# Two matrix layers on a graph batch: the last group reordered, and W2's weights laid out anew

**Profile.** The page is one execution under the profiler, slowest core; times in us unless marked ns, Lnnn a source line. Parts: engine busy times, 40 slices in busy tenths (PEclk is TensorE's granted clock), DMA queues, the critical chain, the costliest instruction groups (busy, mean ns, idle before and its releaser), DMA issues. The chain is left out here.

```text
span 406.6 us, 8038 instructions
## 1 busy us (share of the span) xinstructions
PE 394.6 (97%) x2696; PEld 357.6 (88%) x2696; DVE 336.5 (83%) x1098; ACT 283.5 (70%) x499; POOL 218.0 (54%) x200
## 2 busy tenths in 40 slices
PE   7999999999999999999999999999999999999893
PEld 6889989999898999989899998989999898999681
DVE  3477898897979889798988979798897979887875
ACT  3549575868859586885958678595868859584672
POOL 1835456565555656555565655556565555644122
PEclk9999999999999999999999999999999999999999
DMA  8821407140441615044161513416160441411102
GB/s 258 307 74 42 167 3 207 54 171 37 96 165 54 206 54 184 24 110 151 54 206 55 164 44 93 168 54 206 54 183 25 97 164 54 155 54 27 52 1 104
DMA packets 19489, 44.50 MB, mean 109 GB/s; under 512 B 4340, under 2 KB 4468, under 8 KB 19444
## 3 DMA queue, kind: packets, MB, share of 16 engines
q1 hardware_dynamic: 19016, 43.20, 32.4%
q10 hardware_dynamic: 432, 0.79, 0.5%
HBM read 35.56 MB, written 8.42 MB: 108 GB/s over the span
## 5 line engine op out<-in xcount | busy, mean ns | idle before, releaser
L271 PE MATMUL ps<-w_hi,h_lo 128*128 128x258 f32 x256 | 74.0, 289 | 0.0
L271 PE MATMUL ps<-w_hi,h_hi 128*128 128x258 f32 x256 | 73.0, 285 | 0.0
L271 PE MATMUL ps<-w_lo,h_hi 128*128 128x258 f32 x256 | 72.3, 282 | 0.0
L999 POOL TENSOR_TENSOR q<-sq 128x512 f32<-128x512 f32 x31 | 43.2, 1395 | 41.2 <-ACT sq L520 41.2
L271 PE MATMUL ps<-zt_hi,w_lo 128*128 128x512 f32 x128 | 53.6, 419 | 0.0
L513 ACT ACTIVATE h<-ps,vec_cols 128x512 f32<-128x512 f32 x64 | 43.8, 685 | 13.1 <-PE ps L271 11.4
L988 POOL TENSOR_TENSOR u_lo<-u,u_hi 128x512 fp32r<-128x512 f32 x28 | 36.2, 1291 | 29.4 <-ACT u_hi L527 24.9
L271 PE MATMUL ps<-zt_hi,w_hi 128*128 128x512 f32 x128 | 50.7, 396 | 0.0
L271 PE MATMUL ps<-zt_lo,w_hi 128*128 128x512 f32 x128 | 50.5, 395 | 0.0
L543 ACT ACTIVATE x<-r,nmr,rstd 128x256 f32<-128x256 f32 x64 | 33.3, 591 | 23.2 <-DVE nmr L722 23.2
L271 PEld LDWEIGHTS ps<-w_lo,h_hi 128*128 128x128 f32 x256 | 48.8, 191 | 0.0
(11 more groups left out here) (132 smaller groups left out, 1110.9 us busy)
## 6 DMA issues: line engine op xcount, KB each, us to landing
xt_in<-in_xt SPq DMA_DIRECT2D x16, 512.0 KB, 7.5
x_in<-in_x SPq DMA_DIRECT2D x16, 512.0 KB, 7.1
out_x<-y SPq DMA_DIRECT2D x15, 512.0 KB, 2.6
at_in<-in_adj_t SPq DMA_DIRECT2D x16, 256.0 KB, 5.2
a_in<-in_adj SPq DMA_DIRECT2D x16, 256.0 KB, 5.4
mask_in<-in_nodemask SPq DMA_DIRECT2D x16, 256.0 KB, 6.0
dn_rows<-dn_dram SPq DMA_DIRECT2D x16, 256.0 KB, 4.7
f<-in_w_t SPq DMA_DIRECT2D x2, 512.0 KB, 9.1
```

The source lines that it names most:

```text
L271: mm = nc.tensor.matmul(o, w[a], m[b], start=first and j == 0, stop=last and j == 2)
L999: Q.tensor_tensor(q1[:, half, :], sq[:, 2 * half, :], sq[:, 2 * half + 1, :], ALU.add).then_inc(s["q1_ready"], 1)
```

**Timings so far.**

| | before |
|---|---|
| time, median of 3 | 408.18 us |
| the profiled execution's own time | 408.4 us |
| its span | 406.6 us |
| TensorE busy | 394.6 us (97%) |
| VectorE busy | 336.5 us (83%) |
| ScalarE busy | 283.5 us (70%) |
| GpSimd busy | 218.0 us (54%) |
| TensorE's granted clock, mean | 0.998 |

**Task.**

```python
# layer 0: attention-like weight per node, then a residual layer norm
w = (x @ Wq * (adj @ (x @ Wk * mask))).sum(-1) * mask / 16
x = layernorm(x + softmax(w)[:, :, None] * (x @ Wv))
# layer 1: two hypergraph convolutions around a relu and a layer norm
conv(x, W, b) = Dn * (H @ (Be * (H.T @ (x @ W.T)))) + b     # H = (adj != 0)
h = layer_norm(relu(conv(x, W1, b1)), gamma, beta)           # 512 hidden features
x = layernorm(x + (conv(h, W2, b2) + x))
```

**Modification.** The last group's order is changed on all engines, W2's high part gets rows of 384 elements (258 of them used) and its low part rows of 256, so that the product with the low part has 256 columns, and unused tiles of 16, 104 and 24 elements are put between others.

```diff
+    W2ROW = D + P
-        w2_hi, w2_lo = sb("w2_hi", [P, HC, W2N], F32R), sb("w2_lo", [P, HC, W2N], F32R)
+        w2_hi, w2_lo = sb("w2_hi", [P, HC, W2ROW], F32R), sb("w2_lo", [P, HC, D], F32R)
+        sb("spacer_x", [P, 16])
...
+        sb("spacer_z", [P, 104])
         zt_hi, zt_lo = sb("zt_hi", [P, DC, GN], F32R), sb("zt_lo", [P, DC, GN], F32R)
...
         u0 = sb("u0", [P, GR, W2N])
+        sb("spacer_u", [P, 24])
...
+        ps_last_zt = ps[:, 2:4, :]
...
-            store_half(Group(0, NG - 1), HALVES[0], s["y_ready"], (NG - 1) * GR + 2)
-            store_half(Group(0, NG - 1), HALVES[1], s["y2_ready"], 2)
+            store_one(Group(0, NG - 1), 2, s["y2_ready"], 1)
+            store_one(Group(0, NG - 1), 3, s["y2_ready"], 2)
...
             def split_product(o, w, m, first, last, low=None):
                 for j, (a, b) in enumerate(((1, 0), (0, 1), (0, 0))):
-                    mm = nc.tensor.matmul(o, w[a], m[b], start=first and j == 0, stop=last and j == 2)
+                    mm = nc.tensor.matmul(o if low is None or b == 0 else low, w[a], m[b], start=first and j == 0,
+                                          stop=last and j == 2)
...
-            def z_product(g):
+            def z_product(g, o=ps_zt):
                 pe.wait_ge(s["gp_ready"], g.n + 1)
-                wait(pe, s["u0_ready"], g.n * GR)
+                if g.n < NG - 1:
+                    wait(pe, s["u0_ready"], g.n * GR)
...
             def w1_product(g, hcs):
                 for hc in hcs:
-                    if hc == 2:
+                    if hc == 2 and g.n < NG - 1:
                         wait(pe, s["f_ready"], g.n * GR)
...
             def w2_last(g):
                 for hc in range(HC):
-                    if hc == HC - 1:
-                        pe.wait_ge(s["h_ready"], g.n * HC + HC)
-                        q_transposes(g, ps_last_q)
                     pe.wait_ge(s["h_lo_ready"], g.n * HC + hc + 1)
                     for k in range(GR):
+                        if hc == HC - 1 and k == 2:
+                            pe.wait_ge(s["h_ready"], g.n * HC + HC)
+                            q_transposes(g, ps_last_q)
...
             # TensorE, step of group 14: q's transposes ahead of the last hc of W2's fourth block
-                q_transposes(g, ps_q)
-                w2_product(g, 3)
+                if not early:
+                    q_transposes(g, ps_q)
+                w2_product(g, 3, early)
...
-            z_product(end)
+            z_product(end, ps_last_zt)
...
             # ScalarE, the last group
-            zt_high(end)
-            final_norm(Group(0, NG - 3))
+            zt_high(end, ps_last_zt)
             for hc in range(HC):
                 hidden(end, hc)
                 if hc % 2:
                     squares(end, hc // 2)
+            final_norm(Group(0, NG - 3))
             u_copy(end, ALL, LAST_BANK)
             final_norm(Group(0, NG - 2))
             final_norm(end, HALVES[0], ps_end)
+            act.wait_ge(s["y_ready"], (NG - 1) * GR + 2)
+            act.dma_start(out[end.n, :, 0:2, :], y[:, end.par, 0:2]).then_inc(stored[end.par], 16)
...
             # VectorE, step of group 14
-                final_stats(last)
-                final_aggregate(last)
-                square_sums(g, ps_q)
+                final_stats(last, HALVES[0])
+                for ks in HALVES:
+                    square_sums(g, ps_q, ks)
+                    hidden_stats(g, ks)
...
             # VectorE, the last group
-            hidden_stats(Group(0, NG - 2))
-            final_bias(Group(0, NG - 3))
-            u_rows(Group(0, NG - 2))
-            zt_low(end)
+            for ks in HALVES:
+                u_rows(Group(0, NG - 2), ks)
+            zt_low(end, ps_last_zt)
             base_rows(Group(0, NG - 2))
             final_sum(Group(0, NG - 2), ALL, ps_v, Group(0, NG - 4))
             hidden_low(end, 0)
+            final_stats(Group(0, NG - 3), HALVES[1])
+            final_aggregate(Group(0, NG - 3))
             hidden_low(end, 1)
-            final_stats(Group(0, NG - 2))
             hidden_low(end, 2)
-            final_aggregate(Group(0, NG - 2))
             hidden_low(end, 3)
             square_last(end)
-            square_sums(end, ps_last_q)
+            final_bias(Group(0, NG - 3))
             base_rows(end)
+            final_stats(Group(0, NG - 2))
+            final_aggregate(Group(0, NG - 2))
             final_bias(Group(0, NG - 2))
             for ks in HALVES:
+                square_sums(end, ps_last_q, ks)
                 hidden_stats(end, ks)
             for ks in HALVES:
                 u_rows(end, ks, Group(0, NG - 2))
-            for ks in HALVES:
-                final_stats_last(end, ks)
-                final_aggregate(end, ks)
+            final_stats_last(end, HALVES[0])
+            final_means(end, HALVES[0])
+            final_stats_last(end, HALVES[1])
+            final_variances(end, HALVES[0])
+            final_means(end, HALVES[1])
+            final_variances(end, HALVES[1])
...
             # GpSimd, step of group 14 (late) and what follows it
                 square_pair(g, 1)
+                if late:
+                    x1_rstd(n)
+                    pool.wait_ge(s["nmr1_ready"], n.n + 1)
                 square_blocks(g)
-                x1_rstd(n)
                 if late:
-                    final_rstd(last)
+                    for ks in HALVES:
+                        hidden_rstd(g, ks)
+                else:
+                    x1_rstd(n)
...
-            hidden_rstd(Group(0, NG - 2))
+            final_rstd(Group(0, NG - 3))
             pool.wait_ge(s["u_ready"], (NG - 1) * GR)
             square_pair(end, 0)
             final_rstd(Group(0, NG - 2))
```

More of the change, by code:

```diff
@@ L227, in store, with store_one @@
                     stored[g.par], 16)
-            def store_half(g, ks, sem, count):
+            def store_one(g, k, sem, count):
                 sp.wait_ge(sem, count)
-                sp.dma_start(out[g.n, :, ks[0]:ks[-1] + 1, :], y[:, g.par, ks[0]:ks[-1] + 1]).then_inc(
-                    stored[g.par], 16)
+                sp.dma_start(out[g.n, :, k:k + 1, :], y[:, g.par, k:k + 1]).then_inc(stored[g.par], 16)
             first = Group(0, 0)
@@ L260, in _, with split_product @@
             store(Group(0, NG - 2))
-            store_half(Group(0, NG - 1), HALVES[0], s["y_ready"], (NG - 1) * GR + 2)
-            store_half(Group(0, NG - 1), HALVES[1], s["y2_ready"], 2)
+            store_one(Group(0, NG - 1), 2, s["y2_ready"], 1)
+            store_one(Group(0, NG - 1), 3, s["y2_ready"], 2)
             sp.wait_ge(stored[0], 16 * (NG // 2))
-            sp.wait_ge(stored[1], 16 * (NG // 2 + len(HALVES) - 1))
+            sp.wait_ge(stored[1], 16 * (NG // 2 + 2))
         @block.tensor
         def _(pe):
-            def split_product(o, w, m, first, last):
+            def split_product(o, w, m, first, last, low=None):
                 for j, (a, b) in enumerate(((1, 0), (0, 1), (0, 0))):
-                    mm = nc.tensor.matmul(o, w[a], m[b], start=first and j == 0, stop=last and j == 2)
+                    mm = nc.tensor.matmul(o if low is None or b == 0 else low, w[a], m[b], start=first and j == 0,
+                                          stop=last and j == 2)
                 return mm
@@ L359, in z_product @@
                     for c in range(DC):
-                        mm = nc.tensor.matmul(ps_zt[:, c, k * N:(k + 1) * N], x1[:, g.par, k, c * P:(c + 1) * P],
+                        mm = nc.tensor.matmul(o[:, c, k * N:(k + 1) * N], x1[:, g.par, k, c * P:(c + 1) * P],
                                               gp[:, g.par, k, :], start=True, stop=True)
@@ L379, in w1_product, with w2_product @@
                     mm.then_inc(s["w1_done"], 1)
-            def w2_product(g, k):
+            def w2_product(g, k, split=False):
                 if k >= 2:
@@ L384, in w2_product @@
                 for hc in range(HC):
+                    if split and hc == HC - 1:
+                        q_transposes(g, ps_q)
                     if k == 0:
@@ L388, in w2_product @@
                                        (h_hi[:, hc, k * N:(k + 1) * N], h_lo[:, hc, k * N:(k + 1) * N]),
-                                       (w2_hi[:, hc, :], w2_lo[:, hc, :]), hc == 0, hc == HC - 1)
+                                       (w2_hi[:, hc, 0:W2N], w2_lo[:, hc, :]), hc == 0, hc == HC - 1,
+                                       ps[:, W2_BANK[k], 0:D])
                 mm.then_inc(s["w2_done"], 1)
@@ L401, in w2_last @@
                 for hc in range(HC):
-                    if hc == HC - 1:
-                        pe.wait_ge(s["h_ready"], g.n * HC + HC)
-                        q_transposes(g, ps_last_q)
                     pe.wait_ge(s["h_lo_ready"], g.n * HC + hc + 1)
                     for k in range(GR):
+                        if hc == HC - 1 and k == 2:
```

(34 more changed lines are left out.)

**Outcome.** The kernel needs nearly the same time, 0.24% more.

The changed kernel takes 409.17 us (median of 22 runs, 408.51 to 409.85) against 408.19 us before (22 runs in the same sets): a ratio of 1.0024, with an interval of 1.0017 to 1.0030. It is slower by 1.0 us, where 1.5 us faster was forecast. The spans of the two profiled executions differ by 1.3 us, 407.9 against 406.6; the changed one took 409.65 us, half a microsecond over its median, so its trace shows the loss a little larger than it usually is.

What follows compares the result with a forecast made beforehand. TensorE was taken to bound the groups, and a chain through VectorE, GpSimd and TensorE both ends of the last group. Forecast: 408.2 - 2.1 (steady part) + 0.6 (last group) = 406.7 us, range 404.7 to 408.8.

Steps and rivals of the forecast that it cites:

- The loss between q and u: Last group, VectorE between last q and hidden_stats: group G-1's final_stats, aggregate and root round trip added, 2.3 us later against W1's start.
- W1 1.4 us earlier: Last group's first stage: unstretched ve brings x1 about 0.9 us earlier, u by halves another 0.5, so W1 starts 1.4 earlier.
- The length of the last c2: End of the last group on TensorE: the prediction gave no term for a change in c2's length.
- The pace of the steady part: Every group, W2's 768 matmuls on TensorE: columns' 0.2 us plus 1.9 from falling to about wv's pace, 2.1 us saved.
- a chance of 405 us: Possible better case: W1 speeds up too, giving 405 us; no separate chance stated.
- the 2.5 ns a matmul: Steady part: each of W2's 768 matmuls 2.5 ns shorter from row length and tile places, saving 1.9 us.
- 0.2 us for two columns fewer in a third of W2: Steady part: two columns fewer in a third of W2's matmuls save about 0.2 us in all.
- 0.3 us from the interleaved final statistics: End of the last group: interleaved final statistics take 0.3 us off the 2.3 us loss.
- 0.1 from smaller stores: End of the kernel: smaller stores take 0.1 us off the 2.3 us loss.
- the reordering of the last group: Last group: the later second stage against 1.4 us gained ahead leaves the kernel's end 0.5 to 0.6 us worse.
- The prediction's strongest other side: W2's pace unmoved, only the columns' 0.2 us gained, VectorE's chain costing 2.3 against 1.4 gained: 408.9 us; no separate chance stated.

**Why the prediction was wrong.**

The prediction was 406.7 us, and faster by over 0.2% as the likeliest outcome. The kernel came out 1.0 us slower, at a ratio of 1.0024. The main cause is the new order of VectorE in the last group: the sums, the aggregate and the final bias of group 14, with the wait for GpSimd's root, stand between group 15's last q and its u. With group 14's sums, aggregate and variance put back among the last group's h_lo, its final bias behind the last hve (group 13's final bias moved with them), and all else of the change kept, the kernel took 405.32 us, 0.9930 of the kernel before: 3.8 us less than the change as it was made. About 0.8 us of those are a consequence that the prediction did not see, a drop of TensorE's clock. (Differences between changed kernels are taken from their ratios to the kernel before, which ran beside each.)

Step by step:

- **The loss between q and u, forecast at 2.3 us against the start of W1: right.** From W1's first matmul of group 15 to its first hve (VectorE's last step ahead of GpSimd's rs) it was 13.42 us before (383.15 to 396.57) and 15.68 after (380.74 to 396.42), 2.26 more. Some 3.2 us of work and waiting were put in there, but VectorE before had stood idle for 0.81 us ahead of ssq. Moving only the line that waits for GpSimd's root behind the work that needs no such wait gave back 2.3 us (406.72 us), its share of the clock included.
- **W1 1.4 us earlier (0.9 from a shorter ve, 0.5 from u by halves): right within 0.2.** VectorE's ve, the variance ahead of x1, took 0.17 us in place of 1.10 once GpSimd's sum of squares ran after the root, and from ve to W1 it was 8.19 us in place of 9.45, 1.26 less: 0.93 up to x1, and 0.33 from there to W1.
- **The length of the last c2 (the product G u of group 15): this step failed outright.** The prediction gave it no term, so it took c2 to be as long as before. It took 3.50 us in place of 2.02 in the profiled execution. The base product now runs as soon as W2 is done, TensorE then has nothing to do for 3.6 us while it waits for u, and its granted clock falls from 1.00 to 0.50 (2.4 to 1.2 GHz) before c2 starts. With 32 transposes of no use put into that pause, the clock stayed at 1.00, c2 took 2.23 us and the kernel 408.22 us, 0.8 us less than without them. A shorter pause did nearly as well: at 2.26 us, with the one line moved, the clock stayed at 1.00 in the profiled execution and c2 took 2.23 us too; the mean clock was as high in six of seven executions, and 0.990 in the seventh, which took 0.9 us more. The 0.2 us from 2.02 to 2.23 isn't the clock: u's second half comes later now. By the Trainium skill, page "TensorE: Matmul & The Clock Gate", section "Part 1: The HAM clock gate", TensorE runs at either of two rates according to how busy it has lately been, and an idle array is throttled to the half; the trace agrees with both, with 0.50 behind the pause and 1.00 ahead of it. The prediction wrote that the clock was full in every slice and that the longest wait was 1.5 us, and did not ask whether the change made a longer one, though the diff puts base, and with it TensorE's last independent product, ahead of the very work that holds u back.
- **The pace of the steady part, forecast at 2.1 us: the mechanism was right, the size was not.** The layout alone, without the reordering, gave 1.1 us (406.78 us, 0.9973). W2's matmuls went from 121.0 to 119.1 ns, worth 1.5 us, and W1's from 233.3 to 230.3, 1.2 us, which the prediction left out of its sum (it named it only as a chance of 405 us); the products of gp and u went from 113.6 to 117.6 ns and those of wv and of t lost too, 1.3 us together. The yardstick was bad as well: the stretch of wv that was read had 117.8 ns, while the mean of the whole kernel is 114.3, so that the difference from W2 did not name a gain that was to be had. And the 2.5 ns a matmul of the sum doesn't follow from its rows, which differ by 3.8 ns with two columns' share in it.
- **0.2 us for two columns fewer in a third of W2: not seen, and too small to exclude.** The columns alone measured 407.94 us, 0.9999 (0.9990 to 1.0009), and W2's pace 120.9 ns in place of 121.0.
- **0.3 us from the interleaved final statistics, 0.1 from smaller stores: the first came, the second failed.** Where c2 ran at full clock with the new ending (the run with the one line moved), the time from the first statistics behind c2 to VectorE's last y is 3.29 us (397.76 to 401.05) in place of 3.77 before, 0.48 less. But from the last y to the end of the span it is 3.95 us in place of 3.49, 0.46 more. The last store goes out 1.0 us behind the start of that y in both, and lands 2.5 us later in place of 2.0, though it is half as large (128 KB in place of 256); it has two others in flight with it now, as the first half's y on ScalarE starts 0.4 us ahead of the last y and not 0.7. No run changed the stores alone, so that the three hinder each other is likely but not shown.

In one sum: the layout gives 1.1 us, where 2.1 were forecast; the reordering of the last group costs 2.1 us, where 0.6 were. Of these 2.1, 0.8 is the clock, which had no term; of the other 1.3 the traces show 1.1 (2.26 less 1.26, 0.14 for c2's later second half, 0.46 for the stores less 0.48 from the statistics). Without the clock the kernel would have been at 408.22 us, within 0.1% of the kernel before. Even then the forecast of 406.7 would have missed, by the size of the steady part and by the ending. The prediction's strongest other side, 408.9 us, comes near the measured 409.17 by luck: it had W2's pace unmoved, which moved, and neither the clock nor the stores.

**What to carry to other kernels.**

Before an engine's order is changed at the end of a kernel, follow what the freed engine does next: if TensorE finishes its last independent product early and then waits, the matmuls behind the pause may run at half clock. Let late independent products stand right ahead of the dependent one, and keep an older group's round trip to another engine out of the gap in which the last group's chain runs; here one moved line was worth 2.3 us, a whole block 3.8. What is moved ahead of the chain isn't free either: the aggregate and the variance ahead of the last h_lo made the last q 0.6 us later. And a pace read from one stretch is not a yardstick: take the mean of the product over the kernel, and of all products when tiles are moved.

**What the runs showed of the hardware.**

- The place of tiles in SBUF alone changed the pace of fp32r matmuls, in both directions. The layout, without any other edit, moved W2 from 121.0 to 119.1 ns, W1 from 233.3 to 230.3 and c2 from 113.6 to 117.6, at the same clock and with the same columns (but for two in a third of W2's, which alone left W2 at 120.9). By the Trainium skill, page "SBUF — State Buffer", section "Operand start alignment", a float32 operand may start at any multiple of 4 bytes; all placements here ran, so the trace agrees, but they were not equally fast. The spacers moved the other engines' tiles as well. Which tile's place does it, and which relation of addresses is the good one, wasn't tried apart, and it stays open.
- TensorE's granted clock was 1.00 behind a pause of 2.26 us and 0.50 behind one of 3.6, in the profiled executions. The latter made eight float32 products 3.50 us long in place of 2.23 and cost the kernel 0.8 us by the ratios. Neither is certain: behind the shorter pause one execution of seven had a mean clock of 0.990 and took 0.9 us more, and with the longer one an execution of 22 had 0.996 and was the fastest. With 32 idle transposes in the pause the mean clock was 0.995 or more in all ten, and c2 still began 0.54 us behind the start of u.
- VectorE's smallest operation, four elements a partition, took 1.10 us while GpSimd added two tiles of 512 and 0.17 with GpSimd idle; an h_lo took 1.74 and 1.45 us in place of 0.69 beside another such addition. The four statistics instructions of group 14 took 1.40 us beside the same addition before and 1.40 with GpSimd idle after, so not every VectorE instruction is stretched. That they touch is what the rows show; the means by which they do isn't shown by them.
